# Cross-attention and butterfly FFN kernel: the prologue's work is put in another order and on other engines

## The diff under test

The bias of q is issued on ACT's transfer queue ahead of `ident` and `wq` instead of behind them. On PE, the first half of k of batch 1 goes ahead of the transposes of x (the two banks of that k are exchanged), and the score pairs of batch 0 start before `project_q(2)` and are laid between the projections of q. The transposes of x are copied out of PSUM by ACT (three of the four) and, for the second, by DVE (`turn_x`). The remainders of `q(2)` and `q(3)` go to SBUF instead of PSUM, and their low parts are made by POOL instead of DVE; POOL makes all its low parts of k and of q(2), q(3) ahead of the selector rows. POOL starts the folding of the up table once the second rstd is done, no longer after the last layernorm tile. On ACT and DVE the second half of k of batch 0 goes ahead of q's first parts.

```diff
@@ names
+            xt_turned   (a new semaphore)
@@ rest_of_q
-            return (psum[:, RINGB[mg], :] if n < 4 else q32[:, mg, :])[:, 0:k * NQ]
+            return (psum[:, RINGB[mg], :] if n < 2 else q32[:, mg, :])[:, 0:k * NQ]
@@ PE
+            pe.wait_ge(ctx_in[1], 16)
+            pe.wait_ge(S["o_taken"], 1)
+            project_k(1, 0, OB)
             transpose_x(1)
             transpose_x(2)
             transpose_x(3)
-            pe.wait_ge(ctx_in[1], 16)
             pe.wait_ge(S["v_done"], 1)
-            project_k(1, 0, JB)
-            pe.wait_ge(S["o_taken"], 1)
-            project_k(1, 1, OB)
+            project_k(1, 1, JB)
+
+            pe.wait_ge(S["q_in0"], 16 * SLOTS)
+            pe.wait_ge(kst_in[0], 16 * SLOTS)
+            pe.wait_ge(S["xt_turned"], 1)
             pe.wait_ge(S["xt_done"], 3)
+            score_pair(0, 0)
             pe.wait_ge(S["ql_done"], 1)
             project_q(2)
+            pe.wait_ge(S["v_done"], 2)
+            score_pair(0, 1)
             pe.wait_ge(S["ql_done"], 2)
             project_q(3)
-
-            pe.wait_ge(S["q_in0"], 16 * SLOTS)
-            pe.wait_ge(kst_in[0], 16 * SLOTS)
-            pe.wait_ge(S["xt_done"], 4)
-            pe.wait_ge(S["v_done"], 2)
-            score_pair(0, 0)
-            score_pair(0, 1)
-            pe.wait_ge(S["ql_done"], 3)
-            project_q(4)
             score_pair(0, 2)
             pe.wait_ge(S["k_done"], 3)
-            project_v(1, (0, 1), JB)
+            project_v(1, (0, 1), OB)
             score_pair(0, 3)
-            pe.wait_ge(S["ql_done"], 4)
+            pe.wait_ge(S["qr_done"], 3)
+            project_q(4)
+            score_pair(0, 4)
+            pe.wait_ge(S["qr_done"], 4)
             project_q(5)
-            score_pair(0, 4)
+            score_pair(0, 5)
             pe.wait_ge(S["k_done"], 4)
-            project_v(1, (2,), OB)
-            score_pair(0, 5)
+            project_v(1, (2,), JB)
+            score_pair(0, 6)
             ...
             low_up(0)
-            score_pair(0, 6)
             ...
@@ ACT
+            act.dma_start(bq_sb[:, :], bq).then_inc(S["wq_in"], 16)
             act.dma_start(ident_sb[:, :], ident).then_inc(S["ident_in"], 16)
             act.dma_start(wq_sb[:, :, :, :], wq).then_inc(S["wq_in"], 16)
-            act.dma_start(bq_sb[:, :], bq).then_inc(S["wq_in"], 16)
             ...
+            k_mid(1, 3)
             act.wait_ge(S["wq_in"], 32)
             q_high(0)
-            k_mid(1, 3)
             ...
-            copy_x(1)
+            k_high(2, OB)
             copy_x(2)
             copy_x(3)
-            k_high(2, JB)
-            k_high(3, OB)
+            k_high(3, JB)
+            k_mid(2)
             q_high(2)
-            k_mid(2)
             ...
@@ DVE
+            def turn_x(n):
+
+                t0, k = X_TILES[n][0], len(X_TILES[n])
+                dve.wait_ge(S["xt_ready"], n + 1)
+                dve.tensor_copy(xnT[:, :, t0 * P:(t0 + k) * P].rearrange("p k (t q) -> p t k q", t=k),
+                                psum[:, n % 3, 0:2 * k * P].rearrange("p (t k q) -> p t k q", t=k, k=2))\
+                    .then_inc(S["xt_turned"], 1)
             ...
-            first_stats(1, (5, 6))
             k_rest_in_bank(1, 3)
+            first_stats(1, (5,))
+            k_low(1, 3)
             q_rest(0)
-            k_low(1, 3)
+            first_stats(1, (6,))
             ...
-            k_rest_of(2, JB)
-            k_rest_of(3, OB)
+            turn_x(1)
+            k_rest_of(2, OB)
+            pair_max(0)
+            k_rest_of(3, JB)
+            pair_max(1)
             q_rest(2)
-            q_low(2)
+            pair_max(2)
             q_rest(3)
-            q_low(3)
-            pair_max(0)
-            pair_max(1)
+            pair_max(3)
+            pair_max(4)
+            dve.wait_ge(S["ql_done"], 3)
             q_rest(4)
-            pair_max(2)
-            pair_max(3)
+            pair_max(5)
+            dve.wait_ge(S["ql_done"], 4)
             q_rest(5)
-            for p in range(4, 8):
-                pair_max(p)
+            pair_max(6)
+            pair_max(7)
@@ POOL
-            pool.wait_ge(S["ln_done"], TILES)
+            pool.wait_ge(S["ln_rstd"], 4)
             pool.wait_ge(S["up_in"], 16)
             low_stages(False, "low_up")
             k_low(2)
             k_low(3)
+            pool.wait_ge(S["kl_done"], 4)
+            q_low(2)
+            q_low(3)
+            pool.wait_ge(S["ql_done"], 4)
             pool.wait_ge(S["identb_in"], 16)
-            pool.wait_ge(S["kl_done"], 4)
             selectors(0)
             pool.wait_ge(S["sel_done"], 1)
-            q_low(4)
-            pool.wait_ge(S["ql_done"], 5)
             selectors(1)
             pool.wait_ge(S["sel_done"], 2)
+            q_low(4)
             q_low(5)
+            pool.wait_ge(S["ql_done"], 6)
```

More of the change, by code:

```diff
@@ L150, in program @@
             x_in0 x_in1 ctx_in0 ctx_in1 ctx_in2 wq_in wk_in wv_in ident_in identb_in up_in wexp_in cu_in down_in wcon_in misc_in
-            dve_set sel_done sel_in ln_stats ln_rstd ln_done xt_ready xt_done q_ready qh_done qr_done qm_done ql_done
+            dve_set sel_done sel_in ln_stats ln_rstd ln_done xt_ready xt_done xt_turned q_ready qh_done qr_done qm_done ql_done
             q_in0 q_in1 q_in2 mean_col kst_in0 kst_in1 kst_in2
@@ L711, in _ @@
             q_mid(3)
+            copy_v(2, (0, 1), OB)
             q_high(4)
             q_mid(4)
-            copy_v(2, (0, 1), JB)
             q_high(5)
             q_mid(5)
-            copy_v(3, (2,), OB)
+            copy_v(3, (2,), JB)
             def keep_up(j):
```

## The computation

```python
# x (8,112,256), ctx (8,375,192), 16 heads of 16
x = x + cross_attention(layernorm(x), ctx)     # q = xn@Wq+bq, k = ctx@Wk+bk, v = ctx@Wv+bv,
                                               # softmax(clip(q k^T * 0.25)) v, then @Wo + bo
h = layernorm(x) @ W_exp + b_exp               # 256 -> 1024
h = butterfly(h, up_weights, 1024)             # 10 stages of 2x2 mixing at stride 2^s
h = gelu(h + up_bias)
h = butterfly(h, down_weights, 1024)
x = x + h @ W_con + b_con + down_bias          # 1024 -> 256
```

## The kernel as it stood

| | |
|---|---|
| median of 3 runs | 203.02 us (202.4 to 204.13) |
| profiled execution | 203.42 us, span 201.6 us |
| PE busy | 181.4 us (90% of the span) |
| DVE, ACT, POOL busy | 136.5, 122.0, 122.4 us |
| chain that ended last, by engine | PE 60%, DVE 15%, ACT 10%, DMA 7%, issue 4% |
| chain, `bq_sb` transfer | 5% |
| mean granted TensorE clock | 0.992 of full speed |

### Its profile

One profiled execution on the slowest core, in us unless ns is written; L12 is line 12 of the kernel. 1 busy time (PEld: TensorE's weight loads), 2 busy tenths in 40 slices (PEclk: granted clock), 3 DMA queues, 4 the chain that ended last, 5 costly groups with the idle time before them and its releaser, 6 DMA issues.

```text
span 201.6 us, 4731 instructions
## 1 busy us (share of the span) xinstructions
PE 181.4 (90%) x1842; PEld 139.5 (69%) x1842; DVE 136.5 (68%) x312; ACT 122.0 (61%) x246; POOL 122.4 (61%) x100
## 2 busy tenths in 40 slices
PE   0869979699999999999899998798899999999994
PEld 0558546467668677677477586566687897789994
DVE  5656387666679688687687786894969988543111
ACT  1335635666875876858648758579866489990000
POOL 0122988079999999999999999991002270047000
PEclk9988999999999999999999999999999999999999
DMA  6988999747509929549047075000000000000111
GB/s 175 337 252 208 319 228 246 149 176 174 122 3 241 246 70 269 180 113 188 25 118 176 2 176 115 3 0 5 0 5 2 0 3 0 0 0 29 52 52 52
DMA packets 14178, 22.74 MB, mean 113 GB/s; under 512 B 2274, under 2 KB 12132, under 8 KB 13860
## 3 DMA queue, kind: packets, MB, share of 16 engines
q1 hardware_dynamic: 12912, 21.27, 41.6%
q10 hardware_dynamic: 1236, 1.10, 2.1%
HBM read 8.87 MB, written 0.92 MB: 49 GB/s over the span
## 4 chain that ended last, share of the span: by engine, by line
PE 60%; DVE 15%; ACT 10%; DMA 7%; issue 4%; SPq 2%; ACTq 1%; DVEq 0%
PE psum L308 9%; PE psum L608 9%; PE psum L318 9%; PE psum L592 8%; PE psum L329 6%; PE psum L346 6%; DVE negmax L879 6%; PE psum L361 5%; DMA bq_sb<-in_bq 5%; ACT qst L683 4%; PE psum L379 3%; ACT probs L742 2%; DMA kst<-k_part 2%; PE psum L472 2%; SPq L229 2%
## 5 line engine op out<-in xcount | busy, mean ns | idle before, releaser
L879 DVE TENSOR_REDUCE negmax<-psum 112x2 f32<-112x750 f32 x64 | 57.3, 928 | 13.1 <-PE psum L329 11.7
L742 ACT ACTIVATE probs<-psum 128x448 f32<-128x448 f32 (+1 forms) x84 | 42.8, 543 | 13.7 <-PE psum L346 12.0
L346 PEld LDWEIGHTS psum<-qst,kst 112*128 112x128 bf16 x384 | 23.2, 97 | 15.2 <-issue 5.2
L346 PE MATMUL psum<-qst,kst 112*128 112x112 bf16 x384 | 31.5, 213 | 2.3 <-ACT probs L742 1.1
L329 PE MATMUL psum<-kst,qst 96*112 96x375 bf16 x128 | 30.0, 326 | 3.5 <-DVE negmax L879 2.9
L308 PE MATMUL psum<-ctx_sb,wk_sb 96*128 96x375 f32 (+1 forms) x64 | 24.9, 515 | 6.6 <-DMA ctx_sb<-in_ctx 6.0
L361 PE MATMUL psum<-probs,v_sb 128*17 128x113 f32 (+1 forms) x768 | 24.7, 262 | 0.2 <-DVE o_p L959 0.2
L318 PE MATMUL psum<-wv_sb,ctx_sb 96*128 96x256 f32 (+3 forms) x96 | 24.0, 388 | 0.1
L592 PE MATMUL psum<-x1T,wup 128*128 128x384 f32 (+1 forms) x96 | 21.4, 374 | 0.4 <-DVE x1T L1150 0.4
L308 PEld LDWEIGHTS psum<-ctx_sb,wk_sb 96*128 96x128 f32 (+1 forms) x64 | 11.8, 203 | 12.5 <-issue 8.4
L318 PEld LDWEIGHTS psum<-wv_sb,ctx_sb 96*128 96x128 f32 (+3 forms) x96 | 18.2, 193 | 3.0 <-DVE k_rest L859 0.5
(11 more groups left out here) (118 smaller groups left out, 322.0 us busy)
## 6 DMA issues: line engine op xcount, KB each, us to landing
kst<-k_part SPq DMA_DIRECT2D x42, 192.0 KB, 3.5
ctx_sb<-in_ctx SPq DMA_DIRECT2D x8, 281.2 KB, 5.4
qst<-q_all SPq DMA_DIRECT2D x12, 168.0 KB, 4.9
kst<-probs SPq DMA_DIRECT2D x6, 192.0 KB, 4.2
wexp_sb<-in_wexp SPq DMA_DIRECT2D x1, 1028.0 KB, 7.8
wcon_sb<-in_wcon SPq DMA_DIRECT2D x1, 1024.0 KB, 7.4
table<-in_fu SPq DMA_DIRECT2D x1, 1016.0 KB, 9.7
table<-in_fd SPq DMA_DIRECT2D x1, 1016.0 KB, 6.0
```

What stands on the lines that cost most here:

```text
L346: last = mm(block_of_scores(s)[:, j, :], kst[0:KROWS, b % 3, h, P * c:P * c + P], queries(b)[0:KROWS, h, :], start=True, stop=True)
L742: af(probs[0:m, s % 6, :, 0:NQ], block_of_scores(s)[0:m], ACT.Exp).then_inc(S["exp_done"], 1)
L879: dve.tensor_reduce(negmax[:, 2 * p:2 * p + 2, 0], psum[0:NQ, bank:bank + 2, 0:NKV], AX.X, ALU.max, negate=True).then_inc(S["s_done"], 1)
```

## Measured

New time over old: 1.0174, so slower.

The kernel became slower: a median of 208.78 us (206.52 to 209.74, four runs) against 202.83 us. The ratio is 1.0174, with a 95% interval of 1.011 to 1.0239, so it is 1.1 to 2.4% slower. The profiled execution took 206.52 us, with a span of 204.7 us (before 201.6).

The account below looks back on a forecast made before the run. The prologue was taken as paced by PE's start on q and DVE's eight row maxima, with PE nearly dense afterwards. 203.0 - 2.4 + 0.3, and a little for fewer PE gaps, gave 200.7 us, range 198.9 to 202.7.

Parts of the forecast that it names:

- With bq in front, q starts about 0.8 us earlier (identity and wq slip a little): Prologue, PE's 1.55 us wait for bq before q's projection: issuing bq first starts q about 0.8 us earlier.
- If the shorter wait spares part of the clock's drop, up to 1 us comes back: Prologue, q's eight projections (2.85 us at PE clock 0.83): a shorter wait returns up to 1 us, counted as 0.5.
- The maxima start near 22.5 us, and the eighth ends near 34 instead of 36.37: Prologue, DVE's eight row maxima: start near 22.5 us, not 27.12, eighth ends near 34; 2.4 us gained in all.
- What the prologue gives up should come off the end almost whole: After the first 42 us PE is nearly dense, so the 2.4 us gain reaches the end, some 0.3 us lost in the tail.
- The feared wait of the first score pair for q's transfers: Prologue, PE: stacked q transfers landing near 24 us delay projections 1.5 to 2 us; kernel takes about 204.5 us.

## Afterwards

### Why the prediction was wrong

The forecast was 200.7 us, faster; the kernel took 208.78. Two costs made the loss, one that the forecast put at next to nothing and one that it did not have, and neither alone is all of it. With q's bias put back behind `wq` the new kernel took 203.42 us, with VectorE's list of instructions made one shorter 204.88, and with both 201.96, against 202.84 for the kernel before. So the early bias cost 2.9 us (204.88 to 201.96), the one instruction more 1.5 us (203.42 to 201.96), and the rest of the reorder is worth a gain of about 0.9 us.

- **"With bq in front, q starts about 0.8 us earlier (identity and wq slip a little)": this step failed.** The bias did land early, 5.9 us after its issue. But the identity matrix behind it, with which TensorE transposes x, came 8.5 us after its issue instead of 6.5, and TensorE stood 1.87 us for it, ahead of the transposes that all of q waits for. The projections of q began at 14.04 us, not at 11.8. The bias is only 1 KB, but on 128 partitions that is 128 packets of 8 bytes: in the trace's packet records they start from 4.81 us on and the last ends at 6.70, and the identity's 128 packets of 512 bytes start at 6.62 and end at 9.80 us, where without the bias ahead of them they started at 4.81 and ended at 7.01. The size in KB was read as the price. The Trainium skill says in "DMA: Bandwidth & Descriptors", section "Queues, rings and completion order", that each DMA engine consumes one queue's descriptors in ring order; the packet times agree with that. Putting the bias back brought the first scores of step 0 from 42.56 to 40.57 us, and 2.9 us off the median where the list was short in both (204.88 to 201.96).
- **"If the shorter wait spares part of the clock's drop, up to 1 us comes back": it failed in the new kernel, since the wait was not shorter but moved.** TensorE now stood ahead of the transposes, and the eight projections of q took 2.76 us, hardly less than the 2.85 us before. With the bias behind again they took 1.78 us after a wait of 0.38 us. But with the list shortened as well they took 1.78 us after a wait of 1.58 us, as long as the 1.55 us before the change. The kernel before varies here too: with nothing changed ahead of q but twelve memsets while VectorE waited for x, the same eight took 1.78 us after 1.15 us. So no run ties the drop to the length of this wait.
- **"The maxima start near 22.5 us, and the eighth ends near 34 instead of 36.37": right as a mechanism, and undone by the first step.** In the new kernel the row maxima started at 25.38 us, where they had started at 27.12, and the eighth ended at 36.88 us (35.94 + 0.94). With the bias back it ended at 34.88, and with the list shortened as well at 34.23. The first scores of step 0 then came at 39.91 us, 2.2 us before those of the profiled kernel before; but only 1.0 us before those of the two runs that only lengthened the list of the kernel before (40.91 and 40.95 us), and the median gained 0.9 us. So the term was also too large, because the profiled run of before had lost time to the clock (0.83 granted from 10 to 20 us) that those two had not (1.00).
- **"What the prologue gives up should come off the end almost whole": this failed through a step that the forecast did not have.** At the start of step 4 VectorE stood 3.33 us at the branch with which it leaves out the code that clips the scores; that wait was 1.02 us before, and the code was not touched. The kernel before with a single idle memset more at the head of VectorE's list has the same wait (3.38 us) and was slower by a ratio of 1.0065, 1.3 us; the new kernel with one instruction less has 1.02 us there. What counts is the place in the list: in all six traces that have the wait it stands ahead of instruction 756 of that list, counted from 0. Before the change that was the second row maximum behind the branch, and 0.94 us of work stood ahead of a wait of 1.31 us; with one instruction more it is the first, and TensorE, which waits for both maxima, runs dry for longer. Twelve more put it among the instructions that the branch leaves out, and the wait is gone.
- **How much the branch costs goes with TensorE's clock.** Step 4 took 14.94 us with the wait one instruction later, 15.63 with the slow branch where the granted clock stayed at full speed, 17.42 where it was 0.66 from 100 to 105 us, and 19.04 at 0.50, in the longest run of the kernel before with one memset more. By the ratios the slow branch cost 1.3 us when put into the kernel before (1.0065), 2.1 us with the bias behind `wq` (1.0054 against 0.9952; 1.46 us by the medians), and 1.6 us in the new kernel (1.0174 against 1.0097).
- **The feared wait of the first score pair for q's transfers** was there, but small: 0.52 us, at 24.82 us.

That the wait is one for code not yet fetched is the reading that fits, and no run showed it directly. Instruction transfers come as packets of 8 KB and 16 KB, and in step 4 one of 8 KB starts 1.7 us after the reduction of the branch's flag in every trace (at 96.70 us before, at 97.10 in the new kernel). In the six traces with the wait, the wait ends 1.7 to 1.9 us after the start of that packet; with twelve memsets more, VectorE went on at 95.30 us, ahead of its packet at 95.69. The records do not say for which engine the packet is. The Trainium skill, "Runtime: NRT & Kernel Launch", section "Instruction fetch mechanics", says that the sequencer fetches ahead only in order, and that a taken branch out of the pages at hand stops until its page is there. The trace agrees that VectorE can stop behind a branch over code (3.33 us) and that a place in the list decides it; where the pages lie, no run shows. It differs from the simple form of that rule in one thing: in the kernel before, the first maximum at the branch's target ran without the longer wait, and only the one behind it had to wait. Why only the branch of step 4 is hit, though the other steps jump over about as much code, stays open.

### What to carry to other kernels

Price a small transfer by its packets, one for each partition, and see what is queued behind it: 1 KB in 128 packets made the next transfer of its queue land 2 us later. Where an engine's list has branches over long unused arms, a change far away that makes the list one instruction longer can move a stop of some 2 us onto the path: compare the idle time at every branch, above all what the profile marks "issue" (waiting for nothing that it shows), before a reorder is judged, and try a few idle instructions at the head of the list. A stop of the engine that feeds TensorE can cost TensorE's clock on top of the stop: here step 4 became 0.7 us longer where the granted clock stayed at 1.00 (15.63 us against 14.94), and 2.6 us where it was 0.66 (17.42 against 14.78).

### What was not expected of the hardware

VectorE stood 1.02 or 3.33 us at the same branch of the same code, by one instruction more or less in a list of some 1,300; the wait stuck to a position, not to an instruction. Also, the five normalizations of x on VectorE took 3.51 us where they had taken 1.70, in every run in which POOL multiplied the up table at the same time (from 19.07 us on in the new kernel), and their last tile held up the last transpose by 0.91 us. The group of all seven normalizations in the costliest groups of VectorE, new kernel (busy us, mean ns of one, then idle time ahead of them):

```profile
L842 DVE TENSOR_SCALAR xn<-x_sb,agg,rstd 128x256 f32<-128x256 f32 x7 | 4.2, 663 | 1.7 <-POOL rstd L1227 1.7
```

The mean of one is 663 ns, where it was 410 before. Whether the table alone does that was not tried.
